# Three batch norms in a two-block convolution kernel: GpSimd's weight sums start later, the second norm's sums are formed before the last square, the third norm's mean rides as a 129th column

### What does this kernel compute?

```python
# block 0
out = relu(bn(conv1x1(x,   w1, b1), g1, be1))    # 512 -> 128 channels
out = relu(bn(conv3x3(out, w2, b2), g2, be2))    # 128 -> 128
out = bn(conv1x1(out, w3, b3), g3, be3)          # 128 -> 512
x   = relu(x + softplus(residual_scale) * out)
# block 1: 1x1, 3x3, 1x1 with scalar biases, then
x   = relu(out * rscale + rbias + x)
# bn: mean and var over (images, rows, columns);
#     gamma * (x - mean) * rsqrt(var + 1e-5) + beta
```

### What does the change do?

GpSimd waits for VectorE's last low parts of x (`xtl_ready`) before it forms the weight sums, and makes the zero rows before the low part of the sums instead of after it. VectorE's reciprocal moves ahead of the mean in norm 1. In norm 2 everything is kept multiplied by COUNT, the terms without the last square are combined ahead of it, and one instruction instead of two gives the variance; ScalarE's square root takes the factor 1/COUNT. In norm 3 the mean of a is column 129 of `smat`, its square is subtracted by the accumulating products themselves, ScalarE's two copies of the mean go, and the first half of the first w3 tile runs ahead of the product of w3 and `smat`, whose results are handed over in two banks, one after the other.

```diff
@@ GpSimd
             pool.wait_ge(w0u_loaded, 16)
+            pool.wait_ge(xtl_ready, 3 * len(TILED))
             g0, g1, g2 = (flat(raw[:, CT + 3 * i:CT + 3 * i + 3, :]) for i in range(3))
             chain(nc.gpsimd.tensor_tensor(us0[:, 0], g0, g2, ALU.add))
             chain(nc.gpsimd.tensor_tensor(us0[:, 1], us0[:, 0], g1, ALU.subtract))
             nc.gpsimd.tensor_tensor(us0[:, 0], us0[:, 0], g1, ALU.add).then_inc(us0_ready, 1)
             pool.wait_ge(us0_ready, 1)
-            pool.wait_ge(u0h_ready, 2)
-            pool.wait_ge(stats_done, U - 1)
-            split_low(flat(wu0[1][:, 6:12, :]), flat(us0[:, :, :]), flat(wu0[0][:, 6:12, :])).then_inc(u0m_ready, 1)
             pool.wait_ge(conv1_done, U)
             for b in range(2):
                 nc.gpsimd.memset(padded(a1p[b])[:, 0, N:N + RW], 0.0)
                 nc.gpsimd.memset(padded(a1p[b])[:, 1, 0:RW], 0.0).then_inc(pad_ready, 1)
+            pool.wait_ge(u0h_ready, 2)
+            split_low(flat(wu0[1][:, 6:12, :]), flat(us0[:, :, :]), flat(wu0[0][:, 6:12, :])).then_inc(u0m_ready, 1)
@@ ScalarE
-                nc.scalar.activation(std[:, 0:w], var_eps[:, 0:w], ACT.Sqrt).then_inc(std_ready, 1)
+                nc.scalar.activation(std[:, 0:w], var_eps[:, 0:w], ACT.Sqrt, scale=1.0 / COUNT if n == 2 else 1.0).then_inc(std_ready, 1)
...
             nc.scalar.activation(hh[:, :], ps[:, 4, 0:P], ACT.Copy).then_inc(hh_ready, 1)
-            act.wait_ge(m3_done, 1)
-            nc.scalar.activation(mean3[:, :], ps[:, 6, 0:CT], ACT.Copy)
-            nc.scalar.activation(square3[:, :], ps[:, 6, 0:CT], ACT.Square).then_inc(mean3_ready, 1)
@@ VectorE, norms 1 and 2
-            def scale_shift1(n, half_gamma, beta, scale, shift):
+            def scaled_shifted(n, half_gamma, beta, scale, shift, three):
                 nc.vector.tensor_scalar(minus_mean[:, :], mean_off[:, 0:1], -1.0, None, ALU.mult)
-                dve.wait_ge(var_ready, n)
-                chain(nc.vector.reciprocal(r0[:, 0:1], var_eps[:, 0:1]))
                 dve.wait_ge(std_ready, n)
...
-                nc.vector.tensor_scalar(var_eps[:, 0:1], mv[:, 1:2], EPS, None, ALU.add)
+                chain(nc.vector.tensor_scalar(var_eps[:, 0:1], mv[:, 1:2], EPS, None, ALU.add))
+                nc.vector.reciprocal(r0[:, 0:1], var_eps[:, 0:1])
                 chain(nc.vector.scalar_tensor_tensor(mean_off[:, 0:1], mv[:, 0:1], bias, bias, ALU.add, ALU.subtract))
...
-            chain(nc.vector.tensor_scalar(total2[:, 1:2], total2[:, 1:2], 1.0 / COUNT, None, ALU.mult))
+            dve.wait_ge(square_ready, Q)
+            chain(nc.vector.scalar_tensor_tensor(rest2[:, 0:1], square2s[:, Q - 1:Q], EPS * COUNT, total2[:, 1:2], ALU.add, ALU.add))
             y2_unit(Q - 1, 0)
             dve.wait_ge(y2_ready, Q)
-            chain(nc.vector.tensor_scalar(mean2[:, 0:1], sum2s[:, U - 1:U], total2[:, 0:1], 1.0 / COUNT, ALU.add, ALU.mult))
-            chain(nc.vector.scalar_tensor_tensor(rest2[:, 0:1], mean2[:, 0:1], mean2[:, 0:1], total2[:, 1:2], ALU.mult, ALU.subtract))
-            dve.wait_ge(square_ready, Q)
-            nc.vector.scalar_tensor_tensor(rest2[:, 1:2], square2s[:, Q - 1:Q], 1.0 / COUNT, rest2[:, 0:1], ALU.mult, ALU.subtract)
+            nc.vector.tensor_scalar(mean2[:, 0:1], sum2s[:, U - 1:U], total2[:, 0:1], 1.0 / COUNT, ALU.add, ALU.mult)
+            chain(nc.vector.tensor_scalar(allsum2[:, 0:1], sum2s[:, U - 1:U], total2[:, 0:1], None, ALU.add))
+            chain(nc.vector.scalar_tensor_tensor(rest2[:, 1:2], mean2[:, 0:1], allsum2[:, 0:1], rest2[:, 0:1], ALU.mult, ALU.subtract))
+            dve.wait_ge(square_ready, Q + 1)
+            nc.vector.tensor_scalar(var_eps[:, 0:1], square2s[:, Q:Q + 1], rest2[:, 1:2], EPS * COUNT, ALU.subtract, ALU.max).then_inc(var_ready, 1)
             nc.vector.scalar_tensor_tensor(mean_off[:, 0:1], mean2[:, 0:1], col(B2), col(B2), ALU.add, ALU.subtract).then_inc(mean_ready, 1)
+            dve.wait_ge(var_ready, 2)
+            nc.vector.reciprocal(r0[:, 0:1], var_eps[:, 0:1]).then_inc(recip_ready, 1)
             dve.wait_ge(mean_ready, 1)
-            dve.wait_ge(square_ready, Q + 1)
-            chain(nc.vector.scalar_tensor_tensor(var_eps[:, 0:1], square2s[:, Q:Q + 1], 1.0 / COUNT, rest2[:, 1:2], ALU.mult, ALU.add))
-            nc.vector.tensor_scalar(var_eps[:, 0:1], var_eps[:, 0:1], 0.0, EPS, ALU.max, ALU.add).then_inc(var_ready, 1)
-            scale_shift1(2, half_g[:, 1:2], col(BE2), scale2[:, :], shift2[:, :])
+            dve.wait_ge(recip_ready, 1)
+            scaled_shifted(2, half_g[:, 1:2], col(BE2), scale2[:, :], shift2[:, :], -3.0 / COUNT)
@@ VectorE, norm 3
-            nc.vector.tensor_scalar(amean[:, :], amean[:, :], 1.0 / COUNT, None, ALU.mult).then_inc(asum_ready, 1)
+            nc.vector.tensor_scalar(smat[:, P:P + 1], amean[:, :], 1.0 / COUNT, None, ALU.mult).then_inc(asum_ready, 1)
...
-            dve.wait_ge(t_done, 1)
-            for c in range(CT):
-                last = nc.vector.scalar_tensor_tensor(z[:, c, :], ps[:, 7, c * P:(c + 1) * P], 1.0 / COUNT, w3t[:, c, :],
-                                                      ALU.mult, ALU.mult, accum_out=moment3[:, c:c + 1])
+            for b in range(2):
+                dve.wait_ge(t_done, b + 1)
+                t = ps[:, SW + b, :].rearrange("p (h n) -> p h n", h=2)
+                chain(nc.vector.tensor_scalar(w3t[:, 2 * b:2 * b + 2, P:P + 1], t[:, :, P:P + 1], -COUNT, None, ALU.mult))
+                for h in range(2):
+                    c = 2 * b + h
+                    last = nc.vector.scalar_tensor_tensor(z[:, c, :], t[:, h, 0:P + 1], 1.0 / COUNT, w3t[:, c, :],
+                                                          ALU.mult, ALU.mult, accum_out=moment3[:, c:c + 1])
             chain(last)
-            dve.wait_ge(mean3_ready, 1)
-            chain(nc.vector.tensor_tensor(var_eps[:, :], moment3[:, :], square3[:, :], ALU.subtract))
-            nc.vector.tensor_scalar(var_eps[:, :], var_eps[:, :], 0.0, EPS, ALU.max, ALU.add).then_inc(var_ready, 1)
+            nc.vector.tensor_scalar(var_eps[:, :], moment3[:, :], 0.0, EPS, ALU.max, ALU.add).then_inc(var_ready, 1)
@@ TensorE, norm 3
+            conv_a0(0, 0)
             pe.wait_ge(asum_ready, 1)
-            for c in range(CT):
-                last = nc.tensor.matmul(ps[:, 6, c:c + 1], raw3[:, c, :], amean[:, :], start=True, stop=True)
-            last.then_inc(m3_done, 1)
             pe.wait_ge(smat_ready, 1)
             for c in range(CT):
-                last = nc.tensor.matmul(ps[:, 7, c * P:(c + 1) * P], raw3[:, c, :], smat[:, :], start=True, stop=True)
-            last.then_inc(t_done, 1)
-            conv_a(0, 0)
-            conv_a(0, 1)
-            conv_a(0, 2)
-            pe.wait_ge(var_ready, 3)
-            conv_a(0, 3)
+                last = nc.tensor.matmul(ps[:, SW + c // 2, c % 2 * 2 * P:c % 2 * 2 * P + P + 1], raw3[:, c, :], smat[:, :],
+                                        start=True, stop=True)
+                if c % 2:
+                    last.then_inc(t_done, 1)
+            conv_a0(0, 1).then_inc(a_done, 1)
+            for c in range(1, CT):
+                if c == 3:
+                    pe.wait_ge(var_ready, 3)
+                conv_a0(c, 0)
+                conv_a0(c, 1).then_inc(a_done, 1)
```

More of the change, by code:

```diff
@@ L96, in build @@
         hh = place("hh", [P, P], F32, raw3_at + 4 * (CT + 1) * P)
[L97 to L100, removed]
+        smat = place("smat", [P, P + 1], F32, raw3_at + 4 * (CT + 2) * P)
+        WB = 32 * -(-4 * CT * (P + 1) // 32)
+        w3t = place("w3t", [P, CT, P + 1], F32, work_at + AT * 4 * 8 * P)
+        z = place("z", [P, CT, P + 1], F32, work_at + AT * 4 * 8 * P + WB)
+        a0h = place("a0h", [P, 2, N], F32R, work_at + AT * 4 * 8 * P + 2 * WB)
         a0l = place("a0l", [P, 2, (HALF + 1) * RW], F32R, work_at + 4 * VB)
-        assert (AT * 4 + 4) * 8 * P + 4 * NQ <= 4 * XB
+        assert AT * 4 * 8 * P + 2 * WB + 4 * NQ <= 4 * XB
         xh = place("xh", [P, CT, NQ], F32R, work_at)
@@ L117, in build @@
         a2l = place("a2l", [P, NQ], F32R, t2_at + 16 * NQ)
-        assert t2_at + 20 * NQ <= work_at + 56896 and raw3_at + 4 * (CT + 3) * P <= t2_at + 12 * NQ
+        assert t2_at + 20 * NQ <= work_at + 56896 and raw3_at + 4 * ((CT + 3) * P + 1) <= t2_at + 12 * NQ
         def halves(name, n, offset):
@@ L140, in build @@
         sum2s, square2s = small("sum2s", U), small("square2s", Q + 1)
-        total2, mean2, rest2 = small("total2", 2), small("mean2", 1), small("rest2", 2)
+        total2, allsum2, mean2, rest2 = small("total2", 2), small("allsum2", 1), small("mean2", 1), small("rest2", 2)
         mv = small("mv", 2)
@@ L149, in build @@
         minus_off = small("minus_off", CT)
-        mean3, square3, moment3 = small("mean3", CT), small("square3", CT), small("moment3", CT)
+        mean3, moment3 = small("mean3", CT), small("moment3", CT)
         asum, amean = small("asum", Q + 1), small("amean", 1)
```

(54 more changed lines are left out.)

### What did one profiled run look like?

How to read it: one execution, slowest core, us unless ns; L and a number is a source line. 1 busy time by engine, 2 the same in 40 slices (tenths; PEclk the granted TensorE clock), 3 DMA queues, 4 the chain that set the end, 5 groups by cost and what they waited for, 6 DMA issues and landing times.

```text
span 275.4 us, 4006 instructions
## 1 busy us (share of the span) xinstructions
PE 267.1 (97%) x1493; PEld 249.7 (91%) x1493; DVE 237.6 (86%) x387; ACT 199.3 (72%) x281; POOL 39.7 (14%) x39
## 2 busy tenths in 40 slices
PE   8999998999999999999999999999999999999994
PEld 3788785999999969997899899999999999999993
DVE  1888898999999768599899799897997997979784
ACT  3786864789868659669796754976957939483775
POOL 0000044000000039966000202002002000000000
PEclk9999999999999999999999999999999999999999
DMA  7999925000000010000000000040050050505277
GB/s 240 404 423 420 421 87 201 2 0 2 0 0 0 2 39 0 2 1 2 0 0 0 0 2 1 2 204 29 2 233 0 2 233 1 236 11 222 117 300 287
DMA packets 7875, 28.45 MB, mean 103 GB/s; under 512 B 1072, under 2 KB 4400, under 8 KB 7088
## 3 DMA queue, kind: packets, MB, share of 16 engines
q1 hardware_dynamic: 7568, 27.80, 25.4%
q10 hardware_dynamic: 288, 0.40, 0.4%
HBM read 15.35 MB, written 12.85 MB: 102 GB/s over the span
## 4 chain that ended last, share of the span: by engine, by line
PE 76%; DMA 11%; DVE 6%; ACT 3%; SPq 2%; issue 1%; POOL 0%; DVEq 0%; ACTq 0%
PE ps L1209 35%; PE ps L1195 22%; PE ps L1198 11%; DMA x<-x_dram 11%; PE ps L1263 2%; PE ps L1280 2%; ACT x L670 2%; PE ps L1158 2%; PE ps L1257 1%; SPq L292 1%; DVE xl L759 1%; DVE y L953 1%; DVE stats L768 1%; DVE xl L763 1%; ACT xh L432 0%
## 5 line engine op out<-in xcount | busy, mean ns | idle before, releaser
L604 ACT ACTIVATE x<-x,shift 128x784 f32<-128x784 f32 x32 | 30.0, 948 | 12.3 <-DVE x L995 12.1
L1000 DVE TENSOR_TENSOR xl<-x,xh 128x784 fp32r<-128x784 f32 x28 | 26.7, 988 | 7.7 <-ACT xh L611 7.7
L1209 PE MATMUL ps<-vh,wu0h 128*128 128x364 f32 (+1 forms) x96 | 32.2, 335 | 1.1 <-ACT vh L508 1.1
L995 DVE SCALAR_TENSOR_TENSOR x<-ps,scale,x 128x784 f32<-128x784 f32 x32 | 32.2, 1027 | 0.7 <-PE ps L1198 0.6
L1209 PE MATMUL ps<-vh,wu0l 128*128 128x364 f32 (+1 forms) x96 | 32.0, 333 | 0.0
L1209 PE MATMUL ps<-vh,wu1l 128*128 128x364 f32 (+1 forms) x96 | 32.0, 333 | 0.0
L1209 PE MATMUL ps<-vh,wu1h 128*128 128x364 f32 (+1 forms) x96 | 32.0, 333 | 0.0
L1209 PE MATMUL ps<-vl,wu0h 128*128 128x364 f32 (+1 forms) x96 | 30.8, 334 | 0.0
L1037 DVE SCALAR_TENSOR_TENSOR x<-ps,scal,x 128x784 f32<-128x784 f32 x28 | 28.7, 1026 | 0.5 <-PE ps L1198 0.5
L611 ACT ACTIVATE xh<-x 128x1568 fp32r<-128x1568 f32 x14 | 21.1, 1507 | 2.4 <-PE ps L1198 2.3
L338 POOL TENSOR_TENSOR a2l<-y,a2h 128x784 fp32r<-128x784 f32 x6 | 11.4, 1898 | 73.5 <-ACT a2h L584 73.4
(11 more groups left out here) (227 smaller groups left out, 721.1 us busy)
## 6 DMA issues: line engine op xcount, KB each, us to landing
x<-x_dram SPq DMA_DIRECT2D x12, 784.0 KB, 7.6
out_dram<-x SPq DMA_DIRECT2D x5, 1568.0 KB, 5.1
x<-x_dram SPq DMA_DIRECT2D x14, 196.0 KB, 4.7
out_dram<-x SPq DMA_DIRECT2D x7, 392.0 KB, 2.8
out_dram<-x SPq DMA_DIRECT2D x2, 784.0 KB, 3.3
raw<-w_dram SPq DMA_DIRECT2D x1, 1088.0 KB, 5.1
raw<-w_dram SPq DMA_DIRECT2D x1, 576.0 KB, 8.6
raw<-w_dram SPq DMA_DIRECT2D x2, 256.0 KB, 3.0
```

What stands on the lines that cost most here:

```text
L604: nc.scalar.activation(x_quad(q, c), x_quad(q, c), ACT.Relu, bias=shift3[:, c:c + 1]).then_inc(x1_ready, 1)
L995: nc.vector.scalar_tensor_tensor(x_quad(q, c), ps[:, bank:bank + 2, 0:N], scale3[:, c:c + 1], x_quad(q, c), ALU.mult, ALU.add).then_inc(s_ ...
L1000: nc.vector.tensor_tensor(pair(xl[:, c, :]), x_quad(q, c), pair(xh[:, c, :]).bitcast(F32), ALU.subtract).then_inc(xl_ready, 1)
L1209: return nc.tensor.matmul(by_row(ps[:, bank, 0:N])[:, :, a:RW - b], wu[part][:, TILE[k] + dw, :], by_row(v[:, k, :])[:, :, b:RW - a], star ...
```

### How fast was the old version?

| | |
|---|---|
| measured time | 276.56 us |
| span of the profiled execution | 275.4 us |
| TensorE matmuls busy | 267.1 us (97%) |
| VectorE busy | 237.6 us (86%) |
| ScalarE busy | 199.3 us (72%) |
| GpSimd busy | 39.7 us (14%) |
| chain that ended last: TensorE, DMA, VectorE, ScalarE | 76%, 11%, 6%, 3% |

### Faster or slower?

New time over old: 1.0089, so slower.

The changed kernel takes 279.56 us (median of 6 executions, 278.12 to 279.76) against 276.65 us (median of 6, 276.50 to 277.54). The ratio is 1.0089, with a 95% interval of 1.0078 to 1.0101 (the two medians alone would give 1.0105, because the six times after fall into two groups): slower, outside the forecast range of 275.2 to 276.3 us.

The account below looks back on a forecast made before the run. The convolutions were taken as bound by TensorE and unchanged, with gains only at the three serial norms: 0.4 + 0.3 + 0.2 = 0.9 us, from 276.56 to about 275.7 us, range 275.2 to 276.3 us.

Parts of the forecast that it names:

- norm 1: First serial stretch: the last `bn_stats` can start at most 0.7 us sooner; GpSimd's later work leaves a gain of 0.4 us.
- norm 2: Second serial stretch: one instruction after the last square gives the variance at 99.61 us instead of 99.92 us, gaining 0.3 us.
- norm 3: Third serial stretch: VectorE's chain decides; it loses the subtraction, starts products earlier, adds two short instructions, gaining 0.2 us.
- the strongest way to the other side: GpSimd's later sums and low part make norm 1 lose 0.6 us, extra instructions eat norm 3's gain: about 276.9 us.

### Why was the prediction wrong?

It forecast 275.7 us as the sum of three gains, 0.4 us at norm 1, 0.3 us at norm 2 and 0.2 us at norm 3. Measured were 279.56 us, 2.9 us slower than the kernel before.

**The main cause** is norm 1. VectorE's first short instruction on the mean (`mean_off`) reads two tensors from SBUF and was held until GpSimd's 1.81 us subtraction was over: 1.46 us on one column instead of 0.32 us. The change had also moved this subtraction back, by 0.68 us. Together this made the stage 0.55 us longer in the profiled execution (0.73 to 0.80 us in the profiles of five other runs with the same norm 1), and stretched TensorE's idle time ahead of the second convolution from 1.07 us to 1.62 us (1.80 to 1.88 us in the four of them that have 25 warming matmuls too). With the changed norm 1 alone in the kernel before, one profiled execution shows what can follow: TensorE's clock fell to half for some 3.4 us at the start of the convolution, which costs 1.4 us. With the short instructions rewritten to read one tensor from SBUF, and nothing moved, the kernel took 277.36 us instead of 279.56 us, in one group of times. The clock's part can be told apart: with eight more warming matmuls in the idle stretch the instruction is held as before, but none of four executions reached 279.5 us, and the kernel took 278.36 us.

**The step that failed at norm 1.** The prediction saw that the last statistics could start 0.7 us sooner, and they did, by 0.68 us. It put only about 0.3 us against this for GpSimd's later work, without a row that says so. In the profile before, the same instruction took 0.32 us, but it ended only when GpSimd did (45.16 us, against 45.14 us), having started just 0.3 us ahead of that: the duration was what was left of GpSimd's instruction. So the shift hung on the end of GpSimd's subtraction and not on the statistics. Counted from TensorE's first warming matmul this end came 0.69 us later, at 2.84 us instead of 2.15 us, because GpSimd's sums started later and ScalarE's rounding with them; VectorE, which came 0.45 us sooner to the same instruction, only waited longer. Neither of GpSimd's two moves was run without the other; this order is read from the trace. The reciprocal, taken ahead of the mean, gave back 0.15 us of the 0.69 us. The scenario named as the strongest way to the other side had this direction, with 0.6 us lost at norm 1, but not the clock and not the end; it gave 276.9 us.

The Trainium skill, "SBUF — State Buffer", section "Who interferes with whom", says that a VectorE instruction with two SBUF inputs contends with a GpSimd instruction that reads SBUF, and that the one that issues second blocks until the first is over, while one with a single SBUF input outside the two-port modes doesn't contend. By that rule the traces agree: 1.46 us with two inputs, ending within 0.02 us of GpSimd, and 0.27 us with one.

**The clock was not in the sum at all.** The prediction took the stages behind the norm as bound by TensorE and unchanged. The kernel before had 1.07 us of idle time there and a clock of 1.00 behind it; the 25 warming matmuls end 1.62 us ahead of the second convolution in the changed kernel. In the run where norm 1 alone was changed, the clock fell to 0.50 (1.2 GHz instead of 2.4 GHz) 1.2 us after TensorE had begun again behind 1.88 us without a matmul. "TensorE: Matmul & The Clock Gate" of the Trainium skill, section "What's actually happening", says that the throttled state is the default and activity releases it. That trace agrees, in that the clock fell behind a stretch without matmuls. It isn't certain each time: four other profiled executions, with 1.62 to 1.87 us of idle time, kept 1.00 there, and of 20 executions of the changed kernel and of variants with the same norm 1, 9 lie in the upper group. No profile shows the clock of such an execution of the changed kernel itself; that it fell there too is taken from the mean clocks, 0.988 to 0.994 in the four executions at 279.5 us and above (3.4 us at half of the clock are 0.006 of the mean, an estimate from the fall above; a clock that falls behind the last matmul, as in the profiled execution, can account for the rest). The median of 279.56 us is thus partly chance: with its w3t loaded in whole rows, which changes nothing else, the kernel had one of four executions in the upper group and a median of 278.38 us.

**Norm 2 was expected to give 0.3 us and lost 0.08 us.** That one instruction replaces two was right: it saved 0.20 us between the last square and the shift, where 0.3 us was forecast. The step that failed is the assumption that nothing ahead of the last square moves: the instruction that combines the other terms stands, with its wait for the first half's square, ahead of the last unit of y on VectorE. That unit starts 0.29 us later, and the last square 0.28 us later. The sum of that half's square had been read 0.46 us before the combining instruction started, and what held the instruction stays open.

**Norm 3 was right**: forecast 0.2 us, measured 0.19 us from the matrix of moments to the first sum, although 0.95 us of matmuls went from TensorE; VectorE's chain decides there, and the nine sums in a row stayed 8.57 us. Norms 2 and 3 were not run by themselves: their lengths are those of one trace before and one after.

**The end was not in the sum either.** The last computation ends at the same distance from the start of the span as in the kernel before (272.6 us), because what this execution lost at the norms it had won by an earlier start; the last store lands 0.9 us later. VectorE had 448 instructions instead of 450, and with that its last block of instructions was fetched at 273.8 us of the span, in the middle of the last store, instead of at 267.2 us. One DMA engine ended its share of the store after all others. With two empty instructions more on VectorE the fetch was back at 267.5 us, the wait for the last store fell from 3.0 to 2.1 us, and the lower group of times went from 278.1 to 278.3 us down to 277.46 us. Two more on ScalarE, or 16 on TensorE, left the wait at 3.0 us, and with GpSimd's one more left in place the wait was 2.1 us, so that none of these counts is the cause. In all nine traces the wait is 3.0 us where the fetch lies inside the last store (five of them) and 2.1 us where it lies ahead (four). How it delays the store is not shown: the trace doesn't name the DMA engine of a packet, and the fetch itself took 0.31 us, not 0.9 us. The other suspect, the 384 additional pieces in the load of w3t, is ruled out: without them the changed kernel still took 278.38 us, and with them the kernel before took 276.68 us.

Added up: 0.55 + 0.08 - 0.19 + 0.9 is about 1.3 us for the profiled execution, and 1.5 to 1.6 us with the 0.73 to 0.80 us that norm 1 lost in the other profiles; the lower group lies at 278.1 to 278.3 us, 1.5 to 1.6 us above the kernel before. With 1.4 us of the clock it is the upper group, at 279.5 to 279.8 us.

### What carries over to other kernels?

When a short VectorE instruction with two tensors from SBUF ends together with a GpSimd instruction in the profile, take its duration for a wait until a run says otherwise: here, bringing VectorE forward only made it longer, and writing it with one tensor from SBUF ended it. When a serial stretch between two blocks of matmuls changes its length, look at TensorE's idle time ahead of the next block, and let the warming matmuls reach up to it; look at the times of several executions, as one profile can miss a clock that falls in only some of them. And a short instruction put ahead of work on an in-order engine, to save time later, can cost that work its start: 0.29 us here, for 0.20 us saved.

### What did the runs show of the hardware that was not expected?

- Two instructions fewer on VectorE moved a fetch of 8,192 bytes by more than 6 us, from 267.2 to 273.8 us of the span, though two instructions take about 1.1 us there. Why it moved so far stays open; VectorE's last instruction ends at 271.98 us, ahead of the fetch at 273.8 us. That it hangs on VectorE's count is shown by restoring it; one instruction fewer (449, with norm 1 changed alone) did not move it against the end of the last computation. "Runtime: NRT & Kernel Launch" of the Trainium skill, section "Instruction fetch mechanics", says that each engine refills its instruction memory by DMA in blocks of 16 KiB. The fetches on queue 8 of these traces are of 16,384 bytes and taken to be TensorE's: one of them starts at 225.1 us in the changed kernel and at 218.5 us with eight more warming matmuls. Those on queue 14, among them this one of VectorE's, are of 8,192 bytes, so that for them the measurement decides.
- With that one fetch inside the last store one DMA engine ended about 0.9 us behind the others, and the whole kernel with it, as nothing comes after the last store that could hide it.
- With norm 1 changed alone the clock fell 1.2 us after TensorE had started again at full rate, not during the idle time (start at 48.95 us, fall at about 50.1 us), and stayed at half for 3.4 us.
